# Idle matmuls on zeros: 32 partitions of both operands in place of 128

### What is the reference?

```python
h = _mlstm_parallel_stabilized(q, k, v, igate, fgate)   # 8 heads of 16, 64 x 64 decay-weighted scores
x = x + multihead_layernorm(h)                          # q = layernorm(x), k = v = ctx_1024
...
gate = fp4_linear(layernorm(x), w_gate); y = fp4_linear(layernorm(x), w_up)   # 128 -> 352
x = x + fp4_linear(silu(gate) * y, w_down)                                    # 352 -> 128
```

### Which lines change?

A constant `IDLE_ROWS = 32` is new. Every matmul on zeros takes partitions 0 to 31 of `warm` for the stationary operand and for the moving one. The number of these matmuls, their 128 output rows, their 512 columns, their places in the list and their waits stay as they are.

```diff
+IDLE_ROWS = 32
...
             def fill(count):
                 for _ in range(count):
-                    te.matmul(WARMUP[:], warm[:], warm[:].unsqueeze(1).broadcast_to([P, 4, P]), start=True, stop=True)
+                    te.matmul(WARMUP[:], warm[0:IDLE_ROWS, :], warm[0:IDLE_ROWS, :].unsqueeze(1).broadcast_to([IDLE_ROWS, 4, P]), start=True, stop=True)
```

More of the change, by code:

```diff
@@ L1118, in keep_busy @@
                 for _ in range(count):
-                    te.matmul(BUSY[:], warm[:], warm[:].unsqueeze(1).broadcast_to([P, 4, P]), start=True, stop=True)
+                    te.matmul(BUSY[:], warm[0:IDLE_ROWS, :], warm[0:IDLE_ROWS, :].unsqueeze(1).broadcast_to([IDLE_ROWS, 4, P]), start=True, stop=True)
             def fill_wait(count):
```

### What did one profiled run look like?

How to read it: one execution, slowest core, us unless ns; L and a number is a source line. 1 busy time by engine, 2 the same in 40 slices (tenths; PEclk the granted TensorE clock), 3 DMA queues, 4 the chain that set the end, 5 groups by cost and what they waited for, 6 DMA issues and landing times.

```text
span 71.9 us, 1579 instructions; the slowest of 8 cores (64.7 to 71.9 us)
## 1 busy us (share of the span) xinstructions
PE 67.5 (94%) x492; PEld 48.4 (67%) x492; DVE 56.5 (79%) x194; ACT 46.2 (64%) x122; POOL 40.7 (57%) x65
## 2 busy tenths in 40 slices
PE   4997999999999999999999999998999989999960
PEld 1332599798876988878856455654466858979950
DVE  3868999999927846779789995979999989976230
ACT  5122486299968969362979684749586699668600
POOL 7971000550582999999198670076679689981000
PEclk9999999988888888888888888888888888888888
DMA  0799996000000000000000000000000000202021
GB/s 6 255 186 248 285 310 236 11 14 0 0 0 0 0 9 5 0 0 0 0 9 0 0 0 0 0 0 5 5 0 0 0 0 0 73 9 73 0 95 51
DMA packets 1880, 3.38 MB, mean 47 GB/s; under 512 B 208, under 2 KB 1104, under 8 KB 1872
## 3 DMA queue, kind: packets, MB, share of 16 engines
q1 hardware_dynamic: 1872, 3.29, 15.7%
HBM read 2.76 MB, written 0.52 MB: 46 GB/s over the span
## 4 chain that ended last, share of the span: by engine, by line
PE 80%; DMA 6%; ACT 6%; DVE 2%; issue 1%; SPq 1%; ACTq 0%
PE ps L992 12%; PE ps L1109 10%; PE ps L1068 7%; PE ps L1119 7%; PE ps L1031 7%; PE ps L1082 6%; DMA x_all<-x 6%; PE ps L1007 3%; PE ps L967 3%; PE ps L1010 3%; PE ps L1015 3%; PE ps L1099 3%; PE ps L939 3%; PE ps L953 2%; PE ps L946 2%; PE ps L1125 2%
## 5 line engine op out<-in xcount | busy, mean ns | idle before, releaser
L992 PE MATMUL ps<-qbd,kTm 128*128 128x256 f32 x32 | 9.1, 437 | 0.0
L1109 PE MATMUL ps<-wdT,hqT 128*128 128x128 f32 x48 | 7.9, 312 | 0.4 <-ACT hqT L562 0.4
L755 DVE SCALAR_TENSOR_TENSOR C<-ps,D 128x512 f32<-128x512 f32 x8 | 5.4, 690 | 3.4 <-ACT D L488 2.3
L1109 PEld LDWEIGHTS ps<-wdT,hqT 128*128 128x128 f32 x48 | 7.1, 223 | 1.2 <-ACT hqT L562 0.9
L397 POOL TENSOR_TENSOR hg<-hs,hw 128x352 bf16<-128x352 f32 x7 | 6.5, 931 | 2.1 <-DVE hs L865 2.1
L992 PEld LDWEIGHTS ps<-qbd,kTm 128*128 128x128 f32 x32 | 6.9, 223 | 1.1
L488 ACT ACTIVATE D<-ps 128x512 f32<-128x512 f32 x8 | 4.7, 591 | 3.9 <-PE ps L1015 3.9
L1082 PE MATMUL ps<-wT,xqT 128*128 128x352 f32 x16 | 7.2, 541 | 0.0
L1068 PE MATMUL ps<-wT,xqT 128*128 128x352 f32 x16 | 6.9, 542 | 0.2 <-ACT xqT L536 0.2
L383 POOL TENSOR_TENSOR xg<-xs,xw 128x256 bf16<-128x256 f32 x4 | 2.9, 725 | 7.0 <-DVE xs L827 7.0
L929 PE MATMUL ps<-warm 128*128 128x512 bf16 x14 | 5.5, 574 | 1.0 <-DVE warm L620 1.0
(11 more groups left out here) (135 smaller groups left out, 170.5 us busy)
## 6 DMA issues: line engine op xcount, KB each, us to landing
cb<-c SPq DMA_DIRECT2D x1, 840.0 KB, 9.5
wall<-wts SPq DMA_DIRECT2D x1, 576.0 KB, 8.0
x_all<-x SPq DMA_DIRECT2D x2, 256.0 KB, 3.5
ctx_T<-ctxT SPq DMA_DIRECT2D x2, 256.0 KB, 5.0
out<-out_sb SPq DMA_DIRECT2D x3, 128.0 KB, 1.9
pk<-pack SPq DMA_DIRECT2D x1, 128.0 KB, 4.3
cw<-centre SPq DMA_DIRECT2D x1, 128.0 KB, 6.1
out<-out_sb SPq DMA_DIRECT2D x2, 64.0 KB, 1.6
```

The costliest lines, as they stand in the source:

```text
L992: mm = te.matmul(LG[t][:, b2 * 256:(b2 + 1) * 256], kTm[:, b].rearrange("p h s -> p (h s)"), qbd[:, b].rearrange("p a s -> p (a s)"), star ...
L1109: mm = te.matmul(DN[t], hqT[t % RING][:, c, :], wdT[:, c, :], start=(c == 0), stop=(i >= PE_ADDS and c == 2))
```

### How fast was the old version?

| what | value |
|---|---|
| median of three runs | 73.53 us |
| profiled execution, its own time | 73.64 us |
| its span on core 7, the slowest | 71.9 us |
| spans of the eight cores | 64.7 to 71.9 us |
| TensorE busy on core 7 | 67.5 us (94%) |
| VectorE, ScalarE, GpSimd busy | 56.5, 46.2, 40.7 us |
| TensorE's share of the chain that ended last | 80% |

### What was predicted before the run?

TensorE was taken to bound the kernel. With a direct term of 0 and at most 0.4 us gained from a later clock drop, given some chance, 73.53 us became a forecast of 73.4 us, range 71.5 to 75.0 us.

### Did it help?

Change in run time: -4.2%.

The changed kernel takes 70.72 us (70.58 to 70.74, four executions) against 73.62 us (73.4 to 73.83, four executions) of the kernel before on the same chip: a ratio of 0.958, interval 0.956 to 0.961, 2.9 us faster. Comparisons leave out executions in which some cores lose their clock against others, but here every execution of the kernel before took the time that goes with such a loss, so this ratio sets a lost clock against a kept one.

The account below looks back on a forecast made before the run.

Parts of the forecast that it names:

- the direct term: Zero matmuls between FFN products and after the attention: durations of 436 ns stay with fewer rows, so 0 us change.
- the way to the slower side: First matmuls: 32 rows may not raise the array to 2.4 GHz, so 3.6 us of TensorE work runs at half rate.
- the main sum: Whole kernel: zero matmul durations unchanged, clock drop put off at most, gaining at most 0.4 us; forecast 73.4 us.
- Zeros hardly count for the fall to 0.81: Core 7 from about 14 us: the drop comes amid dense matmuls on data, so fewer zero rows should not undo it.
- the gain of 6.6 us: Core 0 at 1.00 ends 6.6 us before core 7 at 0.81; gained if all cores kept 1.00, given little chance.
- the kept clock: All cores at 1.00 to the end: about 66.9 us, given little chance.
- the slow start: Array not raised to 2.4 GHz at the start, work from 9.0 us on at half rate: about 77.1 us.

### Why was the prediction wrong?

The main cause of the measured gain is TensorE's clock: the kernel before had lost it (by the times, in every execution of the comparison), and the changed kernel had kept it. In its profiled execution the kernel before ran cores 2 to 7 at a granted clock of 0.81 from about 13 to 14 us on; the median of its timed executions is 73.62 us. The changed kernel ran at 1.00 and took 70.72 us. The change itself costs time: beside executions that kept their clock it is slower, 70.6 to 70.9 us against 66.9 to 67.4 us, a ratio of 1.057.

- *The zero matmuls keep their place and their columns, so the direct term is 0.* Nearly right for the late ones: with 128 rows there and 32 early the kernel took 70.14 us, with 64 rows in all 70.66 us. That is 0.5 us, of which a step from few rows to 128 takes about 0.1 us. Wrong for the early ones, for the reason below.
- *That 32 rows might not raise the array to 2.4 GHz was set aside as the way to the slower side, at 3.6 us.* This happened. The gates took 375 and 348 ns in place of 275, and core 0, at 1.00 in both profiles, went from 65.3 to 68.5 us. With 32 rows early only the kernel took 70.14 us where the kernel before took 67.67 us. The mechanism and a size near that, 2.4 to 3.2 us, were there; the main sum put it at nothing.
- *Zeros hardly count for the fall to 0.81, so fewer rows of them should not undo it.* This step failed, and it decided the result. Its first half holds: with 128-row zeros left in and the weights of the gates set to zero, no execution in 22 lost its clock (a mean of 0.86 or less on some core), against 18 of 30 of the kernel before on the same two chips. So zeros alone do not bring the clock down; it takes the data of the gates, which fill TensorE from 9 to 12.6 us, just ahead of the fall. The second half does not follow. With all zeros on 32 rows 2 of 11 executions lost the clock, against 17 of 21 of the kernel before beside them. The likely reason is that the zeros set the rate at which the data of the gates is passed: with 32 rows it goes by at half rate until about 13 us. The prediction treated the half rate and the 0.81 as two separate risks, but the loss of about 3 us at the start came together with the gain of 6.6 us.
- *If all cores kept 1.00, the time would be about 66.9 us; little chance.* Right as the time of the kernel before with its clock kept (66.6 to 67.7 us on three chips). The changed kernel with its clock kept took 70.6 to 70.9 us, because it starts slowly. The forecast had the kept clock (66.9 us) and the slow start (77.1 us) as two separate outcomes, both outside its range; the result is the sum of both, so a time between them is no sign that the main sum was near.

That the half rate is what spares the changed kernel is argued, not shown: no run had early zeros of 32 rows and a fast array together, so the lighter load of the early zeros themselves stands as a rival. The late zeros are no rival for the fall near 13 us, as they come only from 33 to 36 us on. The change makes the fall rarer and does not end it. Nor do the two executions of the changed kernel that lost the clock fit the half rate well: a single fall to 0.81 would give their mean of 0.836 over 75.8 us only if it began at an estimated (1 - (1 - 0.836) / 0.19) x 75.8 = 10.4 us, when the array was still at half rate in the profiled executions. They may hold a second drop, to 0.50, instead; they were not profiled, and this stays open.

### What carries over to other kernels?

Zero matmuls that are there to keep TensorE's clock are part of the schedule: on fewer rows they may not raise the array, and then the first work on data pays, here 2.4 us by the time that the gates are done. Such zeros can be worse than none: leaving the early ones out took 68.02 and 69.19 us, keeping them on 32 rows 70.07 and 70.20 us. When a change touches the clock, list the clocks of every core and execution before reading a ratio: here one comparison says 0.958, and another, on a chip where both kernels had executions with a kept clock, says 1.057. Zeroing the data of one stretch, at the same rate and with the same transfers, tells a fall caused by data from one caused by instructions; what is made from that data changes too, and has to come after the fall.

### What did the runs show of the hardware that was not expected?

- The clock column read 1.00 in the first 13 us of the changed kernel while matmuls ran at half rate (375 in place of 275 ns); durations showed it. So a 1.00 at the start does not stand for 2.4 GHz, as it does later. In the kernel with only the late zeros on 32 rows the column did show the drop, 0.50 from 38 to 52 us on one core.
- That drop lasted about 14 us on one core (mean clock 0.904) and 3 us on three more (0.972 to 0.975) in one execution; by the means, two cores had it in the other. The changed kernel has the same late zeros; in eight of its nine executions that kept their clock every core had a mean of 0.997 or more, and in one a single core had 0.975. Why it is mostly spared stays open. A mean of 0.975 stood once in the kernel before too, on one core that kept clear of 0.81 (67.6 us), so late zeros of 128 rows may not rule out a short drop.
- The 0.81 came in pairs of neighbouring cores (0 and 1, 2 and 3, 4 and 5, 6 and 7): on one chip eight of 17 executions of the kernel before had exactly one pair at 0.85. The Trainium skill's page "TensorE: Matmul & The Clock Gate", section "Seeing it yourself", tells of a peak-current limit that takes a whole die to 0.81 once three of its cores run dense matmuls and that zero operands do not trip. The data dependence agrees with these runs (0 of 22 executions with the weights of the gates at zero); the whole die does not, as cores 0 and 1 stood at 0.848 while 2 and 3 kept 1.00.
- The same kernel lost its clock in 1 of 3, 5 of 13 and 13 of 17 executions on three chips, and kept it on every core in the others. Whether the chips differ is not shown by counts this small.
